# Two chained attention layers on one core: the next item's head moved into the trip, output biases as products, normalisation on GpSimd, filling products in the last trip

## The edit

- The texts gain a mark: a step with `+` belongs to the next item. `ln.0+ nx.0+ xt.0+ prep0.0+ kv+ prep0.1+ vs+` and the first nine `sm` pieces of the next item now stand inside `FIRST` and `BOTH`, between the steps of the item before. All three texts have new orders and banks.
- `nx` (normalised rows, four instructions for each item and layer) is emitted on POOL and no longer on DVE, in POOL's place in the list.
- Layer 1's two output biases are no longer added on DVE (four instructions each for an item). The branch's `bout` becomes a row of the weights `wo1`, against a constant 1 in `b2`; `b_proj` becomes one more product of 128x512 into the bank of `proj`.
- `LAST` gains `warm.n.k` steps: n products of 128x512 into the bank of the sums, whose result nobody reads. There are 77 such products in all.
- Waits are added that the new places need.

```diff
+    for word in text.split():
+        name, _, home = word.partition(":")
+        stp = tuple(int(x) if x.isdigit() else x for x in name.rstrip("+").split("."))
+        order[stp, name.endswith("+")] = tuple(int(x) for x in home)
...
 BOTH = steps("""
-    ln.0 nx.0 xt.0:6 lt:4 kv:5 gate.0:3 prep0.0:0 rt:2 vs:1 prep0.1:6 norm.0:4 norm.1:5 norm.2:3 norm.3:2 norm.4:0
...
-    st.0.15.2:0 proj:2 av0.6.0:3 av0.6.1 av0.7.0:1 av0.7.1 den.3 denc
+    lt:5 gate.0:4 prep0.2:2 up.0:0 sm.0.2.2:1 gate.1:6 rt:3 up.1:4 sm.0.3.2:5 prep0.3:2 norm.0:0 norm.1:1 norm.2:3
...
+    sm.1.2.0:2405 av1.0.1 prep0.7:1 st.1.1.0:3246 ln.0+ av0.3.0:0 st.1.1.1:5312 sm.0.12.1:4 sm.0.12.2:6 av0.3.1
+    sm.1.2.1:5314 den.1 st.1.1.2:2605 st.0.8.0:3 sm.0.13.0:1 sm.0.13.1:2 sm.0.14.0:6 sm.0.15.0:4 nx.0+ st.0.9.0:0
...
+    st.1.2.2:6125 xt.0+:4 st.0.14.0:3 st.0.15.0:0 st.0.14.1:6 av1.2.0:1 mt.1.3:2 av0.6.0:5 av1.2.1 st.0.15.1:3
+    st.0.14.2:4 st.0.15.2:0 prep0.0+:6 kv+:2 st.1.3.0:1340 av0.6.1 av0.7.0:6 prep0.1+:1 st.1.3.1:3240 av0.7.1
+    st.1.3.2:5312 vs+:4 sm.0.0.0+:0 sm.0.1.0+:6 sm.0.0.1+:5 sm.0.0.2+:3 av1.3.0:1 sm.0.2.0+:4 av1.3.1 sm.0.1.1+:2
+    tr.0:0 tr.1:6 tr.2:5 tr.3:3 sm.0.2.1+:4 den.3 sm.0.3.0+:1 att:2 sm.0.3.1+:0 sm.0.1.2+:6 proj:3 denc
 """)
...
 LAST = steps("""
...
+    out0.4 out0.5 out0.6 out0.7 ln.1 nx.1 warm.17.0 xt.1:6 warm.6.1 prep1.0:56 v1:0 s1:4 warm.2.2 sm.1.0.0:3125
+    warm.3.3 ex.0:6 ex.1:0 warm.1.4 sm.1.0.1:4361 ex.2:0 ex.3:2 warm.4.5 con.0:5 sm.1.0.2:0423 ex.4:6 ex.5:5 ex.6:1
...
+    st.1.3.2:0615 warm.5.18 av1.3.0:2 av1.3.1 warm.2.19 tr.0:4 tr.1:3 tr.2:0 tr.3:6 warm.5.20 att:1 warm.2.21 proj:5
...
+                elif kind == "nx":                          # in the list of POOL
+                    layer = stp[1]
+                    pool.wait_ge(rstd_made[layer], count(i, rstd_made[layer], 1))
...
+                    for n in range(NB):
+                        last = nc.gpsimd.tensor_scalar(xn[:, n, :], (x_t, x1_t)[layer][:, n, :], mv[:, n, 0:1], rstd[:, n:n + 1],
+                                                       ALU.subtract, ALU.mult)
+                    last.then_inc(xn_made[layer], 1)
...
-                elif kind == "nx":                          # in the list of DVE
...
-                    for n in range(NB):
-                        last = v.tensor_scalar(xn[:, n, :], (x_t, x1_t)[layer][:, n, :], mv[:, n, 0:1], rstd[:, n:n + 1],
-                                               ALU.subtract, ALU.mult)
...
                 elif kind == "ffo":                         # in the list of DVE
...
-                    for n in range(NB):
-                        last = v.tensor_tensor(ps[:, P * n:P * n + P], ps[:, P * n:P * n + P], R("bout"), ALU.add)
-                    last.then_inc(biased, 1)
...
                 elif kind == "proj":                        # in the list of DVE
...
-                    for n in range(NB):
-                        last = v.tensor_tensor(ps[:, P * n:P * n + P], ps[:, P * n:P * n + P], R("bp"), ALU.add)
...
+                elif kind == "warm":                        # in the list of PE
+
+                    pe.wait_ge(drained("out0"), after(i, "out0"))
+                    for _ in range(stp[1]):
+                        mm(banks[SUMS][:], wq_lead[:, 0], x_lead[0][:], start=True, stop=True)
...
+                    mm(ps[:].rearrange("p (n d) -> p n d", n=NB), ones_two[:], bp_two[:].unsqueeze(1).broadcast_to([P, NB, P]),
+                       start=True, stop=False, skip_group_check=True)
                     for n in range(NB):
-                        last = mm(ps[:, P * n:P * n + P], att_t[:, P * n:P * n + P], R("wp"), start=True, stop=True)
+                        last = mm(ps[:, P * n:P * n + P], att_t[:, P * n:P * n + P], R("wp"), start=False, stop=True,
+                                  skip_group_check=True)
...
+    wo1[31], b2[31] = a(L1_ffn_bout), 1
```

More of the change, by code:

```diff
@@ L54 @@
 for _name, _n in [("ident", P), ("wkv", P), ("vs", P), ("maskq", T), ("maskk", P), ("onehot", NG * 32), ("lowmask", 2),
-                  ("bqk", 2 * NG), ("bqk_low", 2 * NG), ("wv", P), ("bv", P), ("wp", P), ("bp", P), ("win", P),
-                  ("bin", 1), ("w1", NE), ("b1", NE), ("w2", NE * 32), ("b2", 1), ("wo1", P), ("bout", P)]:
+                  ("bqk", 2 * NG), ("bqk_low", 2 * NG), ("wv", P), ("bv", P), ("wp", P), ("win", P),
+                  ("bin", 1), ("w1", NE), ("b1", NE), ("w2", NE * 32), ("b2", 1), ("wo1", P)]:
     RES[_name] = (_at, _at + _n)
@@ L83, in steps @@
 def steps(text):
-    words = [word.partition(":") for word in text.split()]
-    return {tuple(int(x) if x.isdigit() else x for x in name.split(".")): tuple(int(x) for x in home) for name, _, home in words}
-FIRST = steps("""
[L90 to L103, removed]
@@ new lines, in steps @@
+    order = {}
+    for word in text.split():
+        name, _, home = word.partition(":")
+        stp = tuple(int(x) if x.isdigit() else x for x in name.rstrip("+").split("."))
+        order[stp, name.endswith("+")] = tuple(int(x) for x in home)
+    return order
+FIRST = steps("""
+    ln.0 nx.0 cut.0 xt.0:0 cut.2 kv:1 prep0.0:2 prep0.1:3 vs:4 sm.0.0.0:5 sm.0.0.1:6 sm.0.1.0:0 sm.0.1.1:1 sm.0.0.2:2
+    sm.0.2.0:3 sm.0.3.0:4 sm.0.1.2:5 sm.0.2.1:6 sm.0.3.1:0 prep0.2:1 sm.0.2.2:4 prep0.3:2 sm.0.3.2:0 max.0.0 cut.1
+    null mt.0.0:0 sm.0.4.0:2 sm.0.5.0:3 gate.0:1 sm.0.4.1:3 sm.0.6.0:0 sm.0.5.1:2 sm.0.7.0:4 up.0:6 sm.0.4.2:0
+    sm.0.6.1:5 st.0.0.0:1 st.0.1.0:3 st.0.0.1:2 st.0.1.1:4 st.0.0.2:6 sm.0.5.2:1 sm.0.6.2:3 st.0.1.2:2 sm.0.7.1:0
+    sm.0.7.2:6 prep0.4:5 st.0.2.0:3 max.0.1 st.0.3.0:1 cut.3 st.0.2.1:0 st.0.3.1:4 st.0.2.2:3 gate.1:5 av0.0.0:0
+    mt.0.1:4 st.0.3.2:2 up.1:3 av0.0.1 av0.1.0:1 sm.0.8.0:0 sm.0.9.0:3 prep0.5:5 sm.0.8.1:6 sm.0.8.2:4 av0.1.1 den.0
+    st.0.4.0:2 st.0.5.0:5 st.0.4.1:6 st.0.5.1:1 ln.0+ st.0.4.2:2 st.0.5.2:3 sm.0.9.1:5 sm.0.9.2:0 prep0.6:2 st.0.6.0:6
+    st.0.7.0:5 st.0.6.1:4 st.0.7.1:3 st.0.6.2:1 sm.0.10.0:5 st.0.7.2:4 sm.0.11.0:0 sm.0.10.1:1 prep0.7:3 sm.0.11.1:2
+    sm.0.10.2:5 av0.2.0:0 sm.0.11.2:3 gate.2:6 nx.0+ av0.2.1 max.0.2 mt.0.2:1 av0.3.0:5 sm.0.12.0:2 sm.0.12.1:1
+    sm.0.12.2:0 sm.0.13.0:3 av0.3.1 den.1 sm.0.14.0:3 sm.0.15.0:1 st.0.8.0:4 st.0.9.0:5 st.0.8.1:0 st.0.9.1:2
+    st.0.8.2:4 st.0.9.2:6 st.0.10.0:0 up.2:5 st.0.11.0:3 st.0.10.1:6 sm.0.13.1:1 st.0.11.1:2 st.0.10.2:0 st.0.11.2:3
+    sm.0.13.2:4 sm.0.14.1:2 sm.0.15.1:5 sm.0.14.2:0 xt.0+:6 sm.0.15.2:4 max.0.3 down:1 av0.4.0:3 mt.0.3:5 av0.4.1
+    av0.5.0:1 den.2 av0.5.1 st.0.12.0:5 st.0.13.0:3 st.0.12.1:0 st.0.13.1:4 st.0.12.2:1 st.0.13.2:2 st.0.14.0:3
+    prep0.0+:6 st.0.15.0:1 st.0.14.1:3 st.0.15.1:5 st.0.14.2:4 st.0.15.2:6 kv+:0 av0.6.0:1 prep0.1+:6 av0.6.1
+    av0.7.0:0 av0.7.1 vs+:6 sm.0.0.0+:2 sm.0.0.1+:3 den.3 sm.0.0.2+:5 sm.0.1.0+:0 sm.0.1.1+:1 sm.0.2.0+:2 sm.0.2.1+:5
+    sm.0.1.2+:0 denc sm.0.3.0+:6 sm.0.3.1+:3
@@ L128 @@
-    st.0.15.2:0 proj:2 av0.6.0:3 av0.6.1 av0.7.0:1 av0.7.1 den.3 denc
+    lt:5 gate.0:4 prep0.2:2 up.0:0 sm.0.2.2:1 gate.1:6 rt:3 up.1:4 sm.0.3.2:5 prep0.3:2 norm.0:0 norm.1:1 norm.2:3
+    gate.2:6 max.0.0 mt.0.0:5 norm.3:2 out0.0 norm.4:0 up.2:4 out0.1 norm.5:3 out0.2 norm.6:5 sm.0.4.0:1 out0.3
+    norm.7:4 out0.4 sm.0.5.0:6 out0.5 sm.0.4.1:2 sm.0.6.0:3 sm.0.4.2:0 sm.0.5.1:1 out0.6 sm.0.7.0:6 out0.7 ln.1 down:2
+    nx.1 st.0.0.0:5 st.0.1.0:4 st.0.0.1:0 st.0.1.1:1 sm.0.6.1:3 sm.0.7.1:6 sm.0.5.2:5 st.0.0.2:4 sm.0.6.2:0 st.0.1.2:2
@@ new lines @@
+    xt.1:1 st.0.2.0:3 st.0.3.0:4 prep0.4:6 st.0.2.1:2 st.0.3.1:5 sm.0.7.2:0 prep1.0:31 st.0.2.2:4 max.0.1 v1:2
+    st.0.3.2:5 s1:6 av0.0.0:0 sm.1.0.0:3451 mt.0.1:2 av0.0.1 prep0.5:3 ex.0:6 sm.0.8.0:4 ex.1:0 ex.2:5 ex.3:1
+    av0.1.0:2 sm.1.0.1:3604 av0.1.1 den.0 sm.1.0.2:5136 con.0:2 ex.4:0 sm.0.8.1:4 sm.0.9.0:5 ex.5:1 st.0.4.0:2
+    mt.1.0:3 sm.0.9.1:6 st.0.5.0:0 sm.0.8.2:4 st.0.4.1:1 ex.6:2 sm.0.10.0:5 ex.7:3 sm.0.9.2:0 st.0.5.1:1 sm.0.10.1:6
+    prep1.1:42 st.0.4.2:5 st.1.0.0:3016 con.1:4 sm.0.11.0:5 sm.1.1.0:2304 st.0.5.2:1 st.0.6.0:5 ffo:6 st.1.0.1:2135
@@ new lines @@
+    sm.0.10.2:0 sm.0.11.1:4 st.0.7.0:2 sm.1.1.1:1630 st.0.6.1:5 st.0.7.1:4 st.0.6.2:2 prep0.6:1 st.1.0.2:5462
+    av0.2.0:3 sm.1.1.2:0541 prep1.2:62 sm.0.11.2:0 av0.2.1 max.0.2 mt.1.1:5 st.0.7.2:4 sm.0.12.0:1 av1.0.0:6 mt.0.2:3
+    sm.1.2.0:2405 av1.0.1 prep0.7:1 st.1.1.0:3246 ln.0+ av0.3.0:0 st.1.1.1:5312 sm.0.12.1:4 sm.0.12.2:6 av0.3.1
+    sm.1.2.1:5314 den.1 st.1.1.2:2605 st.0.8.0:3 sm.0.13.0:1 sm.0.13.1:2 sm.0.14.0:6 sm.0.15.0:4 nx.0+ st.0.9.0:0
+    sm.0.14.1:5 st.0.8.1:1 st.0.9.1:3 st.0.8.2:2 st.0.9.2:0 sm.1.2.2:6134 st.0.10.0:2 sm.0.15.1:0 st.0.11.0:5
@@ new lines @@
+    st.0.10.1:6 sm.0.13.2:1 st.0.11.1:2 sm.0.14.2:3 sm.0.15.2:4 prep1.3:56 st.0.10.2:0 av1.1.0:2 mt.1.2:1 max.0.3
+    mt.0.3:3 av1.1.1 sm.1.3.0:4506 st.0.11.2:1 av0.4.0:3 sm.1.3.1:2415 av0.4.1 av0.5.0:0 st.1.2.0:6234 av0.5.1
+    st.1.2.1:1562 den.2 st.0.12.0:3 sm.1.3.2:4015 st.0.13.0:6 st.0.12.1:2 st.0.13.1:4 st.0.12.2:3 st.0.13.2:0
```

(96 more changed lines are left out.)

6 lines of the change are left out of this document (3 added, 3 removed).

## What the kernel has to compute

```python
x = L0_attn_x                                   # (16, 512, 128) float32
xn = _layernorm(x, axis=-1)
s = _L0_attn_ref(xn, Wq, Wkv, null_kv, Wout)    # softmax(q k^T / 8, causal) k, 16 heads, one k = v
g = _silu(_L0_ffn_ref(xn, w_gate, w_up, w_down))
x = x + s * g
xn = _layernorm(x, axis=-1)
s = _L1_attn_ref(xn, W_qkv, b_qkv, W_proj, b_proj)              # out @ W_proj + b_proj
g = _silu(_L1_ffn_ref(xn, Win, bin_, W1, b1, W2, b2, Wout, bout))   # ... @ Wout + bout
x = x + s * g
```

## Baseline

| | before |
|---|---|
| time, median of 3 runs | 2248.67 us (2247.82 to 2249.0) |
| profiled execution: its own time, its span | 2251.96 us, 2250.2 us |
| granted TensorE clock, mean of the span | 0.978 |
| PE busy | 2119.6 us (94%), 15408 instructions |
| DVE busy | 1659.5 us (74%), 6000 |
| ACT busy | 1238.0 us (55%), 2562 |
| POOL busy | 751.6 us (33%), 1068 |
| chain that ended last | PE 64%, DVE 14%, issue 7%, ACT 5%, POOL 5%, SPq 3%, DMA 2% |

### Its profile

One profiled execution on the slowest core, in us unless ns is written; L12 is line 12 of the kernel. 1 busy time (PEld: TensorE's weight loads), 2 busy tenths in 40 slices (PEclk: granted clock), 3 DMA queues, 4 the chain that ended last, 5 costly groups with the idle time before them and its releaser, 6 DMA issues.

```text
span 2250.2 us, 45604 instructions
## 1 busy us (share of the span) xinstructions
PE 2119.6 (94%) x15408; PEld 1390.5 (62%) x15408; DVE 1659.5 (74%) x6000; ACT 1238.0 (55%) x2562; POOL 751.6 (33%) x1068
## 2 busy tenths in 40 slices
PE   6999999999999999999999999999999999999967
...
PEclk9999999999999999999999999999999999999977
...
DMA packets 86024, 106.50 MB, mean 47 GB/s; under 512 B 13856, under 2 KB 44192, under 8 KB 85664
## 3 DMA queue, kind: packets, MB, share of 16 engines
...
## 4 chain that ended last, share of the span: by engine, by line
PE 64%; DVE 14%; issue 7%; ACT 5%; POOL 5%; SPq 3%; DMA 2%; DVEq 0%; POOLq 0%; ACTq 0%
PE bank L1050 9%; PE bank L1152 7%; PE bank L1002 7%; DVE bank L766 6%; PE bank L1003 5%; PE bank L967 5%; PE bank L980 4%; PE bank L896 3%; POOL key_sum L452 3%; PE bank L897 3%; PE bank L898 3%; DVE rowmax L766 2%; PE bank L1017 2%; DVE o L817 2%; SPq L391 2%
## 5 line engine op out<-in xcount | busy, mean ns | idle before, releaser
L766 DVE CUSTOM_DVE_ANT_0 bank<-bank,res,s_null 128x384 f32<-128x384 f32 (+3 forms) x1024 | 517.0, 557 | 85.7 <-PE bank L967 80.1
L766 DVE CUSTOM_DVE_ANT_0 bank<-bank,res 128x512 f32<-128x512 f32 (+3 forms) x1024 | 469.8, 525 | 41.5 <-PE bank L980 29.5
L439 POOL TENSOR_SCALAR_AFFINE_SELECT probs<-probs 128x256 f32<-128x256 f32 x512 | 199.0, 413 | 781.9 <-ACT probs L548 781.6
L548 ACT ACTIVATE probs<-bank 128x384 f32<-128x384 f32 (+1 forms) x768 | 372.9, 537 | 109.2 <-PE bank L1003 106.6
L560 ACT ACTIVATE probs<-bank 128x384 f32<-128x384 f32 (+1 forms) x768 | 338.6, 540 | 63.4 <-PE bank L1017 61.0
L1002 PE MATMUL bank<-q_two,k_lead 128*128 128x256 f32 (+2 forms) x1024 | 346.8, 354 | 15.0 <-DMA q_max<-max_t 10.3
L1050 PE MATMUL bank<-probs,v 128*64 128x512 f32 (+3 forms) x2048 | 321.1, 442 | 1.0 <-POOL probs L439 0.6
L1003 PE MATMUL bank<-q_max,k_rest 128*128 128x256 f32 (+2 forms) x1024 | 315.2, 325 | 0.0
L766 DVE DVE_READ_ACCUMULATOR2_ANT rowmax<- 128x1 f32 x2048 | 291.7, 142 | 0.0
L967 PE MATMUL bank<-k_lead,q_two 128*128 128x256 f32 (+2 forms) x1024 | 265.5, 347 | 7.7 <-issue 5.0
L452 POOL TENSOR_TENSOR key_sum<-key_sum,probs 128x512 f32<-128x512 f32 (+1 forms) x256 | 258.4, 1009 | 20.1
(11 more groups left out here) (147 smaller groups left out, 3151.4 us busy)
## 6 DMA issues: line engine op xcount, KB each, us to landing
...
q_max<-q_max SPq DMA_DIRECT2D x128, 128.0 KB, 2.3
...
q_st<-max_t SPq DMA_DIRECT2D x128, 8.0 KB
...
```

The lines of the kernel that those rows point to most:

```text
L439: last = nc.gpsimd.affine_select(pr[:, j], pr[:, j], [[0, 2], [1, P]], ALU.is_ge, 0.0, base=0, channel_multiplier=-1)
L548: nc.scalar.activation(probs[0][:, h % GH, a:b], ps[:, 0:b - a], ACT.Exp, scale=float(D0) ** -0.5).then_inc(drained(stp), 1)
L766: last = v.tensor_tensor_reduce(ps[:, at:at + w], ps[:, at:at + w], R("maskq")[:, T - w:T], 1.0, s_null[:, h, qb:qb + 1] if layer == 0 els ...
```

## A guess before measuring

The prediction took PE to bound the trips, so only its idle time or less work could shorten them. Trips 39 us, last trip 6 us, and end with first order 2 us summed to 47 us: 2202 us, range 2175 to 2238 us.

## Timing with the edit

Run time went down by 0.63%.

The kernel takes 2236.95 us (median of 6 runs, 2229.97 to 2238.94), against 2248.47 us before in the same comparison: a ratio of 0.9937, with a 95% interval of 0.9926 to 0.9949. It is 11.5 us faster, a quarter of the 47 us that were forecast. The profiled execution took 2233.28 us (span 2231.6 us), one of its faster ones, and that of the kernel before, with 2251.96 us, was one of its slower ones, so the two traces differ by 18.6 us and not by 11.5.

The account below looks back on a forecast made before the run.

Parts of the forecast that it names:

- 3.0 us less had been counted: PE's idle time per trip: 2.5 of 2.7 us at the head, perhaps 0.5 of the other 2.4 us through the new order.
- PE bounds the trips: In the trips: PE busy for 125.9 of 131 us, while DVE, ACT and POOL have 32 us or more to spare.
- With the head inside the former trip, other products run during these waits. I expect 2.5 of the 2.7 us: Trip head: PE idles 2.7 us a trip awaiting cut transposed rows and normalised rows; 2.5 us of it would go.
- Net 2.6 us for each of 15 trips: 39 us less: Trips: idle time gained at the head and through the new order, less about 0.43 us for the bias product.
- Moving the normalisation to POOL and taking the biases off DVE is off the path in the trips: In the trips: neither move was on the path; no gain or loss was counted for them.
- The shorter end after `proj` and the new first order together give 2 us: Kernel's end after `proj` and first trip's order: 2 us gained together.
- I count 6 us gained: Last trip: a full clock would give some 10 us, but the 77 filling products sometimes delay real ones; 6 us counted.
- The way to the other side that was named: Trips: new waits of some 4 us each eat the head's gain, ending at about 2265 us; slower had chance 0.09.

## Afterwards

### Why the prediction was wrong

The kernel became 11.5 us faster, not 47. The main cause is that two new waits of PE replaced those that the change removed: 2.2 us a trip ahead of `lt` (the transposes of the softmax sums), for a copy that waits on the end of layer 1, and 1.4 us a trip for rows that POOL normalises. PE's idle time in a trip went from 5.0 to only 4.7 us, where 3.0 us less had been counted. With the copy released by the products of `proj` instead of by the DVE operations behind them the kernel took 2208.9 us, with the normalisation back on DVE 2223.4 us, and with both 2191.9 us, 45 us less than the changed kernel and 57 us less than before. The second cause is the start: up to the first `lt` the kernel takes 19.1 us more, where the forecast had a small gain. Against both stood a fall of PE's busy time, 1.8 us a trip, that was not forecast.

Point by point:

- "PE bounds the trips": right. PE was busy for 96% of a trip before and after, and for 98% with both new waits taken out.
- "With the head inside the former trip, other products run during these waits. I expect 2.5 of the 2.7 us": this is the step that failed. The wait before the first products on the rows did go (20.5 us to 0 in 14 trips). But the head had also stood between the end of layer 1 and `lt`, and with `proj` moved to the trip's end nothing covered that chain any more: product, two DVE operations of 0.70 and 0.69 us, the copy of 0.60 us. A wait removed from an in-order list is gained only if no other wait stood hidden behind it.
- "Net 2.6 us for each of 15 trips: 39 us less": the 15 stretches between the first and the last `lt` became 35.0 us shorter in the profiled executions, near the forecast, but this is luck. In a trip (2.1 us shorter) idle time gave 0.3 us, not 3.0, and PE's busy time fell by 1.8 us although the bias product added 0.49 us. The clock is a small part of that: in the 13 trips the lower level held for 27.3 us before and 20.5 us after, and the whole difference is 0.5 us a trip. Where the rest comes from stays open; no run was made for it.
- "Moving the normalisation to POOL and taking the biases off DVE is off the path in the trips": wrong for the normalisation. One instruction takes 799 ns on POOL where DVE took 344 ns, and the four of an item and layer take 3.1 instead of 1.1 us from the first start to the last end, and PE waits for them. The Trainium skill's page "GPSIMD Engine Reference", in its opening, calls GpSimd the wrong choice for ordinary elementwise arithmetic, where the Vector engine is roughly twice as fast. The trace agrees, with 2.3 times.
- "The shorter end after `proj` and the new first order together give 2 us": the term that was mis-sized most, by 21 us. The stretch up to the first `lt` took 19.1 us more. It holds more of the next item (30 products, 10.6 us of PE's busy time), and the last trip, which is relieved of them, was only 2.1 us shorter than the others, because its PE then lacked work (8.0 us idle). With the old orders, and all else of the change, the stretch took 112.1 us, against 104.0 before: most of these 8.1 us is PE's wait for normalised rows, which grew from 11.2 to 17.9 us with POOL making them. With item 0 in the old order and the next item's start behind it the stretch took 127.5 us, so the new order of the first trip is not the cause. With the normalisation on DVE in the new order, the first transposes started at 10.3 instead of 15.2 us, but the stretch was only 2.0 us shorter.
- "I count 6 us gained" in the last trip: right in kind. The last stretch got 2.7 us shorter: the filling products gave 5.0 us by the trace without them (its clock 0.87 against 0.73), and the slower normalisation took some 2 us back.
- The way to the other side that was named, new waits of 4 us a trip, was right in size (3.6 us for the two), though it ate the forecast gain of idle time without making the kernel slower. It was not right in kind: it named bank drains, maxima and POOL's in-order list, but one wait is for a copy behind layer 1, and in the other POOL starts its four instructions right behind their input and is simply slow at them.

The sum of the two profiled executions: 19.1 us more at the start, 2.3 us less in the first whole trip, 27.8 us less in the next 13, 4.9 us less in the one without a head, and 2.7 us less at the end: 18.6 us less. The medians show 11.5 us less, because the profiled execution before was 3.5 us above its median and the one after 3.7 us below; which of the drops of the clock an execution meets differs from run to run.
